# Mamba's layer norm: the mean's subtraction as two float32 matmuls, the product one piece later, three weight blocks issued earlier

**Profiler page.** One profiled execution on the slowest core, in us unless ns is written; L12 is line 12 of the kernel. 1 busy time (PEld: TensorE's weight loads), 2 busy tenths in 40 slices (PEclk: granted clock), 3 DMA queues, 4 the chain that ended last, 5 costly groups with the idle time before them and its releaser, 6 DMA issues.

```text
span 2828.2 us, 48355 instructions; the slowest of 8 cores (2810.1 to 2828.2 us)
## 1 busy us (share of the span) xinstructions
PE 2389.2 (84%) x16340; PEld 1127.4 (40%) x16340; DVE 1800.9 (64%) x1868; ACT 1819.5 (64%) x2744; POOL 1411.6 (50%) x738
## 2 busy tenths in 40 slices
PE   6657887788876888686767999999889988999999
PEld 2223333233332333232223444444656653444444
DVE  3579998999988999899997554330356663200000
ACT  2568997689975888777872753763355555744643
POOL 2468998689986899987883100200181144100000
PEclk8878998899987999898878999999989998999999
DMA  6654424443344444341214576233101121222234
GB/s 182 177 108 95 107 76 123 125 120 95 71 123 129 114 104 101 89 125 60 68 47 170 192 234 204 71 111 101 38 17 46 32 80 57 74 77 76 76 99 143
DMA packets 131808, 292.37 MB, mean 103 GB/s; under 512 B 17152, under 2 KB 25792, under 8 KB 129360
## 3 DMA queue, kind: packets, MB, share of 16 engines
q1 hardware_dynamic: 127360, 254.37, 29.6%
q0 software_dynamic: 4208, 34.90, 7.4%
HBM read 295.74 MB, written 57.90 MB: 125 GB/s over the span
## 4 chain that ended last, share of the span: by engine, by line
PE 54%; ACT 15%; DVE 15%; issue 10%; DMA 3%; POOL 2%; SPq 0%; DVEq 0%; ACTq 0%; POOLq 0%
PE ps L2098 15%; PE ps L2115 15%; DVE X L1581 11%; ACT AR L1431 8%; PE ps L2181 5%; PE ps L1153 4%; PE ps L1269 3%; PE ps L1245 2%; PE ps L2260 2%; ACT L1431 2%; PE ps L1138 1%; ACT L1415 1%; PE ps L1212 1%; DVE AR L1591 1%; PE ps L1167 1%
## 5 line engine op out<-in xcount | busy, mean ns | idle before, releaser
L1581 DVE TENSOR_TENSOR_SCAN X<-AR,ps 128x512 bf16<-128x512 f32 x1024 | 1201.5, 1245 | 66.4 <-PE ps L1245 34.5
L1037 POOL TENSOR_TENSOR AR<-X 128x2048 bf16<-128x2048 bf16 x256 | 1040.3, 4064 | 50.3 <-DVE X L1581 50.2
L1431 ACT ACTIVATE AR<-AR 128x512 f32<-128x512 f32 x1024 | 652.4, 712 | 21.6 <-DVE X L1581 20.7
L2098 PE MATMUL ps<-AR 128*128 128x512 bf16 x2048 | 448.1, 380 | 1.3 <-DVE X L1568 1.3
L1245 PE MATMUL ps<-AR 64*128 64x128 bf16 x4096 | 218.8, 230 | 268.0 <-DVE X L1581 253.6
L2115 PE MATMUL ps<-AR 128*128 128x512 bf16 x2048 | 443.0, 379 | 1.5 <-ACT AR L1960 1.5
L2060 DVE TENSOR_TENSOR X<-AR,X 128x512 f32<-128x512 f32 x64 | 43.6, 692 | 472.3 <-ACT AR L2000 472.3
L1960 ACT ACTIVATE AR<-AR 128x1024 bf16<-128x1024 bf16 x256 | 258.6, 1048 | 123.8 <-DMA AR<-w1c 68.0
L1269 PE MATMUL ps<-AR 128*128 128x512 bf16 x1024 | 307.7, 429 | 14.7 <-POOL AR L1037 14.7
L1245 PEld LDWEIGHTS ps<-AR 64*128 64x128 bf16 x4096 | 132.0, 99 | 454.7 <-issue 454.1
L2098 PEld LDWEIGHTS ps<-AR 128*128 128x128 bf16 x2048 | 200.6, 98 | 246.1 <-issue 7.2
(11 more groups left out here) (142 smaller groups left out, 2479.6 us busy)
## 6 DMA issues: line engine op xcount, KB each, us to landing
AR<-w1c SPq DMA_DIRECT2D x128, 256.0 KB, 2.7
AR<-w SPq DMA_DIRECT2D x64, 512.0 KB, 4.8
AR<-w2c SPq DMA_DIRECT2D x128, 256.0 KB, 3.4
AR<-ip_bf SPq DMA_DIRECT2D x112, 256.0 KB, 3.7
AR<-x_fm SPq DMA_DIRECT2D x80, 256.0 KB, 5.1
AR<-op_bf SPq DMA_DIRECT2D x32, 512.0 KB, 5.6
AR<-cdg SPq DMA_DIRECT2D x48, 256.0 KB, 3.5
X<-ip_pk SPq DMA_DIRECT2D x16, 512.0 KB, 6.1
```

Of the source, the lines that this page charges most:

```text
L1037: gp.e.tensor_tensor(out=flat(C.hc[J % 2]).rearrange("p (k e) -> p k e", k=2), in0=C.hh[J % 4], in1=C.cbc[q % 2][:, 2 * j:2 * j + 2, :], o ...
L1431: act.e.activation(out=C.dec[P % 4][:, n, :], in_=C.dtt[s % 2], func=AF.Exp, scale=C.av[:, c, 2 * p + n:2 * p + n + 1]).then_inc(S["act_ex ...
L1581: f = ve.e.tensor_tensor_scan(out=C.hh[J % 4][:, P % 2, n * TQ:(n + 1) * TQ], data0=C.dec[P % 4][:, n, :], data1=b[:, :, n], initial=0.0 i ...
L2098: i = pe.e.matmul(pairs[m][:, ch * 512:ch * 512 + 512], C.wu[n % NW][:, k, :], xn[ch][:, k, :], start=(k == 0), stop=(k == 7))
```

**Old kernel.**

| | us |
|---|---|
| measured, median of 3 | 2834.42 |
| measured, lowest to highest | 2831.9 to 2841.05 |
| profiled execution | 2829.7 |
| its span, slowest core | 2828.2 |
| spans of the 8 cores | 2810.1 to 2828.2 |
| VectorE busy, 500 to 1000 us (mamba) | 469.19 of 500 |
| TensorE busy, same stretch | 398.82 of 500 |
| ScalarE busy, same stretch | 394.71 of 500 |
| TensorE busy, 1580 to 1620 us (FFN) | 40.00 of 40 |

**Reference program.**

```python
x = x + mamba(layernorm(x), in_proj_w, conv_w, ...)   # the change acts here
x = x + ffn(layernorm(x), w1, b1, w2, b2)             # and at the start of this
x = x + attention(layernorm(x), Wq, ...)
x = x + ffn(layernorm(x), w1, b1, w2, b2)

def _layernorm(x, axis=-1, eps=1e-5):
    m = jnp.mean(x, axis=axis, keepdims=True)
    v = jnp.var(x, axis=axis, keepdims=True)
    return (x - m) / jnp.sqrt(v + eps)

# mamba's recurrence, h has 2048 channels x 16 states
def step(h, t):
    dc, ic, c = t
    h = dc * h + ic
    y = jnp.einsum('bdn,bn->bd', h, c)
    return (h, y)
```

**Patch.** For quarters 1 to 3, ScalarE's copy of x into the bank is replaced by a float32 matmul with the identity, followed by a second float32 matmul that adds a row of -1 times the mean's first row into the same bank; VectorE's subtraction is gone there and only its product is left. The product is planned at the start of the next item (`nx`), and the bank is held until then. Quarter 0 and the norm of x1 keep both VectorE operations. Apart from this, w1 blocks 4, 5 and 6 are issued between and behind the first two magnitude loads, ahead of the loads that end mamba, instead of by the FFN's own loop.

```diff
@@ def work(self, it):
+        if self.copied:
+            self.now.append(("nx", *self.copied[1:]))
+            self.drop(self.copied)
+            self.copied = None
...
             if 0 < it[1] < NQ:
                 self.take(it)
                 self.free("xs", self.xs[it])
-                self.drop(it)
+                self.copied = it
@@ SyncE, with the last output projection's weights
                     fetch_magnitude(sp, C, 0)
+                    fetch_block(sp, C, AHEAD)
                     fetch_magnitude(sp, C, 1)
+                    for n in range(AHEAD + 1, NW):
+                        fetch_block(sp, C, n)
@@ SyncE, load_xs
             elif old[0] == "ap":
-                sp.wait_ge("act_apc", on - 8)
+                sp.wait_ge("pe_sub", on - 8)
@@ TensorE
             elif kind == "ap" and 0 < it[1] < NQ:
-                bank(it)
+                less_mean(*it[1:])
...
+    def less_mean(q, k):
+        name = ("ap", q, k)
+        i = M.xs[name]
+        pe.wait_ge(f"m_xs{i % 4}", 16 * (i // 4 + 1))
+        b = bank(name)
+        pe.e.matmul(b, C.identf, C.xsl[i % 4], start=True, stop=False)
+        pe.wait_ge("act_mean", q + 1)
+        pe.e.matmul(b, C.minus, C.mean[0][0:1, :], start=False,
+                    stop=True).then_inc(S["pe_sub"], 1)
@@ ScalarE
-            elif kind == "ap" and 0 < it[1] < NQ:
-                to_bank(*it[1:])
...
@@ VectorE
-            elif kind == "ap" and it[1] < NQ:
+            elif kind == "nx" or kind == "ap" and it[1] == 0:
                 normalize(*it[1:])
@@ def normalize(q, k):
         if q == 0:
             x = C.x0[:, k, :]
             ve.wait_ge(f"m_x0{k}", 16)
+            ve.wait_ge("act_rstd", 2)
+            ve.e.tensor_tensor(out=x, in0=x, in1=C.mean[0],
+                               op=ALU.subtract).then_inc(S["ve_sub"], 1)
+            ve.wait_ge("ve_sub", n + 1)
         else:
             x = C.work(M.bank["ap", q, k])
-            ve.wait_ge("act_apc", n - 7)
-        ve.wait_ge("act_rstd", 2 * q + 2)
+            ve.wait_ge("pe_sub", n - 7)
+            ve.wait_ge("act_rstd", 2 * q + 2)
         if q >= 2:
             ve.wait_ge("pe_ip", M.ip["z", 16 * (q - 2) + 15] + 1)
-        ve.e.tensor_tensor(out=x, in0=x, in1=C.mean[0],
-                           op=ALU.subtract).then_inc(S["ve_sub"], 1)
-        ve.wait_ge("ve_sub", n + 1)
         ve.e.tensor_tensor(out=C.xn[q % 2][k], in0=x, in1=C.rstd[0],
                            op=ALU.mult).then_inc(S["ve_xn"], 1)
@@ SyncE, sp_ffn
-            if n > 128 * f:
+            if n > (128 if f else NW - AHEAD):
                 fetch(n + AHEAD - 1)
@@ set up by VectorE
+    ve.e.tensor_copy(out=C.identf, in_=C.idf[:, 0:128])
+    ve.e.memset(C.minus[:], -1.0)
```

More of the change, by code:

```diff
@@ L51 @@
     "pe_st", "pe_ip", "pe_xc", "pe_xp", "pe_bt", "pe_out", "pe_dt", "pe_vt",
-    "pe_inp", "pe_dd", "pe_sum",
-    "act_sq", "act_mean", "act_rstd", "act_apc", "act_xbp", "act_z", "act_xb",
+    "pe_inp", "pe_dd", "pe_sum", "pe_sub",
+    "act_sq", "act_mean", "act_rstd", "act_xbp", "act_z", "act_xb",
     "act_dtraw", "act_bcr", "act_dt", "act_vT", "act_exp",
@@ L251, in mamba_buffers @@
         self.rstd = [al([128, TQ], F32), xf[:, 2, 1, :]]
+        self.minus = al([1, 128], F32)
+        self.identf = al([128, 128], F32)
         self.py = self.bank(4)
@@ L1349, in root @@
                          scale=-0.5).then_inc(S["act_rstd"], 1)
[L1351 to L1359, removed]
     def conv_input(it):
@@ L1460, in side @@
                 variance(it[1])
-            elif kind == "ap" and it[1] < NQ:
+            elif kind == "nx" or kind == "ap" and it[1] == 0:
                 normalize(*it[1:])
-            elif kind == "ap":
+            elif kind == "ap" and it[1] >= NQ:
                 normalize_x1(*it[1:])
@@ L1509, in normalize_x1 @@
             in1=C.mean[q > NQ], op=ALU.subtract).then_inc(S["ve_sub"], 1)
-        ve.wait_ge("ve_sub", n + 1)
+        ve.wait_ge("ve_sub", n + 1 - 8 * (NQ - 1))
         ve.e.tensor_tensor(out=C.fxn[0][q - NQ][:, k, :], in0=tmp,
```

**After the run.** The edit saved 0.89% of the run time.

| | before | changed |
|---|---|---|
| median of 4 runs, us | 2837.74 | 2807.09 |
| ratio, 95% interval | | 0.9911 (0.9881 to 0.994) |
| span of the profiled execution, mean of the 8 cores, us | 2818.3 | 2792.4 |
| its slowest core, us | 2828.2 | 2802.3 |

The medians hold all four runs of each kernel; the ratio leaves out one disturbed run of each. The kernel became 0.9% faster, within 0.6 to 1.2%; the forecast was 2812 us, range 2798 to 2829.

The account below looks back on a forecast made before the run. The prediction took VectorE to bound the kernel in mamba, its scans taking 1184.9 of 1380 us. Its terms, 16.5 + 8 - 6 + 4 = 22.5 us off 2834.4, gave about 2812 us, 8 times in 10 between 2798 and 2829.

Parts of the forecast that it names:

- The subtraction, forecast as 16.5 us in line with the scans: In mamba's norms: 24 VectorE subtractions of 0.689 us, all in line with the scans, would go, saving 16.5 us.
- The idle time, forecast as half of 16.7 us: In mamba: VectorE's 16.7 us of waiting for ScalarE's copy would be halved by the product coming one item later, saving 8 us.
- TensorE, forecast as 35 us of matmuls that cost 6 us: In mamba: 48 added float32 matmuls, 35 us, would mostly fit TensorE's waits for scans; 6 us charged for new scan waits.
- The strongest way to a slower kernel: In mamba: TensorE's 35 us delay `inp` in full and its x waits (15.4 us) delay scans; 13 us slower, about 2848 us.
- The early blocks, forecast as 4 us: At the FFN's start: w1 block 4 there early would take 4 us off TensorE's 5.95 us of idle time.

**Why the sum was right and its terms were not.**

**Main cause.** The change made the kernel 0.9% faster (2807.09 against 2837.74 us, ratio 0.9911) chiefly because VectorE takes up a piece one item after it was put into the bank. The three stretches of mamba in which a norm is applied took 270.2 us before (mean of the 8 cores). With that deferral alone, copy and subtraction left where they were, they fell by 17.3 us of the 20.6 us that they fell by in the changed kernel (23.1 us in a second run of the same norm, with w1's blocks left as before), and the kernel reached a ratio of 0.993 (0.99 to 0.9959). With the matmuls alone and no deferral the same stretches grew by 11.5 us.

**The subtraction, forecast as 16.5 us in line with the scans.** It did go: VectorE is busy 16.0 us less in the norms than with the deferral alone. But its idle time rose there by 12.6 us (20.5 to 33.1), so subtracting on TensorE was worth 3.3 us on top of the deferral, or 5.8 us by the second run. This is the step that failed most: busy time taken off the bounding engine counted in full in every norm. In quarter 1, where TensorE was busy 42.2 of 74.1 us, it did count in full: VectorE's busy time fell by 5.5 us, its idle time didn't rise, and the stretch fell by 6.2 us. In quarters 2 and 3, where TensorE was already busy 78.7 of 99.7 and 58.6 of 79.1 us, VectorE's busy time fell by 5.2 and 5.3 us, and its idle time rose by 9.1 and 4.3 us.

Only a part of the new idle time is before `inp`. Of the waits with a named cause, 17.9 us with the deferral alone and 33.0 us in the changed kernel, scans that wait for `inp` rose by 5.3 us (3.6 by the second run), the waits before a piece by 4.1 us (2.3), and scans that wait for ScalarE's exponentials by 5.7 us (6.7). Together this is 15.1 us; it is 12.6 us of idle time because about 2.5 us of short gaps without a named cause are gone. That last path was in no sum. ScalarE takes z, a product of mamba's input projection, out of its bank between the exponentials and in order, and TensorE now reaches the matmuls that make this z later. The norm of quarter 2, first with the deferral alone (core 7, 484 to 584 us), then in the changed kernel (core 1, 471 to 577 us):

```profile
ACT L1390 <- PE ps L1158: 10.0, 4, 2.9
...
DVE X L1586 <- ACT AR L1436: 4.0, 2, 2.6
...
DVE X L1586 <- PE ps L1250: 1.9, 1, 1.9
```

```profile
ACT L1394 <- PE ps L1163: 28.0, 4, 12.7
...
DVE X L1591 <- ACT AR L1440: 7.7, 3, 2.6
...
DVE X L1507 <- PE ps L1215: 6.4, 2, 4.2
...
DVE X L1591 <- PE ps L1266: 4.2, 3, 2.0
```

The first line of each is ScalarE's wait for z. That the longer wait is what makes the exponentials late is read from the order of ScalarE's queue; no run took it away.

**The idle time, forecast as half of 16.7 us.** The prediction held that 15.4 of the 16.7 us that VectorE waits for the copy begin as ScalarE's wait for x, which cannot be removed but only moves, and gave the later product 8 us. That reading was wrong: the two waits are in different quarters. Of the 16.7 us, 12.4 us are in quarter 1, where ScalarE's copy never waited for x; all of the 15.4 us are in quarters 2 and 3, where VectorE waited 4.3 us for the copy. What held the copies of quarter 1 was ScalarE's own queue. The two longest of the four waits there, 5.85 and 4.30 us, stood behind the work at the turn of a step (165.16 to 172.94 us and 197.03 to 203.47 us: z, the step size and the first exponentials, with three table loads of 1.28 us, and in the first case the reciprocal root), the two of 1.14 us behind an eviction. So the later work on a piece could remove far more than half: with the deferral alone the wait fell to 5.1 us, all of it in quarter 1, and the norms fell by 17.3 us. This term was too small by half. On the mean of the cores 16.2 us of idle time vanished; 11.7 us of them were in front of the subtraction (17.0 to 5.3), and the rest is a second gain, as scans wait 2.1 us less for exponentials and 2.3 us less for `inp`. In the kernel before, the longest wait of quarter 1 and one behind an eviction:

```profile
173.69 0.70 DVE L1494 TENSOR_TENSOR ps<-ps,AR 128x512 f32<-128x512 f32 x1 [5.85 <-ACT ps L1358]
...
187.44 0.60 ACT L1422 ACTIVATE AR<-ps 128x512 bf16<-128x512 bf16 x1 [4.96 <-PE ps L1229]
...
187.94 0.60 ACT L1358 ACTIVATE ps<-AR 128x512 f32<-128x512 f32 x1
...
188.64 0.70 DVE L1494 TENSOR_TENSOR ps<-ps,AR 128x512 f32<-128x512 f32 x1 [1.14 <-ACT ps L1358]
```

The second copy itself waited for nothing, but it stood behind an unrelated eviction that waited 4.96 us for TensorE's transposes. With the deferral the same delay is there (4.33 us) and touches nothing, as VectorE works on the piece of the item before:

```profile
189.95 0.68 DVE L1499 TENSOR_TENSOR ps<-ps,AR 128x512 f32<-128x512 f32 x1
...
189.98 0.60 ACT L1427 ACTIVATE AR<-ps 128x512 bf16<-128x512 bf16 x1 [4.33 <-PE ps L1234]
190.47 0.59 ACT L1363 ACTIVATE ps<-AR 128x512 f32<-128x512 f32 x1
```

The Trainium skill, PSUM — Partial Sum Buffer, section "Engine vs sequencer instructions", says that the queues of ScalarE and VectorE are strict FIFO; the trace agrees: in the kernel before, the copy starts 0.50 us behind the eviction's start and no sooner.

**TensorE, forecast as 35 us of matmuls that cost 6 us.** The count was wrong: 48 float32 matmuls are 96 instructions, 58.4 us. The rows of the kernel before had shown it: its statistics call 40 float32 matmuls between 100 and 1480 us, and their line stands there with 80, 64 on one tile and these 16:

```profile
L1138 PE MATMUL ps<-X,AR 128*128 128x512 f32 x16 | 9.6, 683 | 0.0
```

The 6 us were charged for scans that wait for `inp`, and that size was about right, 5.3 us against the deferral alone (3.6 by the second run). As the work was nearly twice what was reckoned, that is in part luck. What was missing were the two other waits, before the pieces and for the exponentials, with which VectorE's idle time grew by 12.6 us (10.0 by the second run). The run that left the mean's matmul out, half of the added matmuls, got 7.0 us back.

The strongest way to a slower kernel was forecast as all of this work in front of `inp`. It did not come true with the deferral. Without it the norms did become 11.5 us slower, but by another way: VectorE's product waited for the second matmul, 40.7 of 64.1 us of idle time, and scans waited 5.6 us for `inp`. The last scan came 14.7 us later than before, the early blocks gave a part back, and the kernel's time can't be told from the time before (ratio 1.0002, 0.9972 to 1.0032).

**The early blocks, forecast as 4 us.** With the norm's change alone the FFN's start took 53.0 us, with both 47.9 us: 5.1 us there and 5.4 us at the end. The mechanism was the one forecast: the block no longer keeps ScalarE waiting, and TensorE's idle time before its first sum of squares fell from 5.95 to 0.94 us.

**Together.** 16.5 + 8 - 6 + 4 = 22.5 us was forecast. Measured in the stretches: 17.3 (deferral) + 3.3 (matmuls for copy and subtraction, net) + 6.0 (FFN's start, of which 5.1 shown to be the blocks) = 26.6 us, and 25.9 us in the mean span. The total came out because the deferral was undervalued by 9 us and the net gain of the exchange (16.5 - 6 = 10.5 us) overvalued by 7. That these two errors nearly cancel was luck. The split is one of two: with the matmuls already in, the deferral takes 32.1 us off the norms (281.7 to 249.6), and without it the matmuls add 11.5.

**Why quarter 2 gained nothing.** In the second and third norms output projections run between the pieces as well, and TensorE has little time left: over the second, steps 17 to 21, it is busy 95.4 of 103.6 us (79.0 of 103.7 before), in the first norm 54.7 of 67.9. The length of the second stretch then goes with TensorE's clock. In the changed kernel's trace, cores 4 and 2, the stretch of steps 17 to 21 (us, then busy us and instructions of PE, PEld, DVE, ACT and POOL, granted clock, DMA share, GB/s):

```profile
468.00:577.00 109.00, 98.05 (x568) 38.47 (x576) 88.01 (x84) 66.85 (x96) 71.47 (x39) 0.87 0.47 121
```

```profile
473.00:571.00 98.00, 88.98 (x571) 36.55 (x579) 88.01 (x85) 67.14 (x96) 71.88 (x40) 0.98 0.50 136
```

The same work on VectorE, 88.01 us, takes 109 us at a granted clock of 0.87 and 98 us at 0.98. Over the eight cores the stretch ranges from 97.7 to 109.4 us, longer where the clock is lower; before the change it ranged from 102.7 to 105.3 us at 0.85 to 0.89. With the deferral alone, and TensorE at 78.7 us, it takes 99.7 us: in quarter 2 the matmuls cost 3.9 us net (1.9 by the second run), in quarter 1 they gain 6.2 us. A full TensorE is not the whole answer, though: in the third norm it is busy 70.6 of 78.1 us, and with the matmuls that stretch still took 1.0 us less than with the deferral alone, at a mean granted clock of 0.96 against 0.86 (0.92 against 0.90 in quarter 2). The clock differs in quarter 1 as well, 0.88 with deferral and matmuls and 0.74 with either alone. How much of each stretch is the clock stays open, as no run held the clock while changing the work.

**What to carry to other kernels.**

When the bounding engine waits for a small producer on another in-order engine, first move the consumer one item later; that holds a bank longer, and here it gave 17.3 us where taking half of the pieces' VectorE time away gave 3.3 us more. Moving an operation off the bounding engine was worth its duration only where the engine that received it had time left (57% busy in quarter 1, 79 and 74% in quarters 2 and 3): compare the idle time that appears with the busy time that went, and follow the receiving engine's delay to every engine that waits for it. Before one wait is called the source of another, look whether both fall into the same stretch. Count instructions in the profile's rows, not calls in the source, before pricing a matmul, and split a stretch by stage: three repetitions of the same change gained 15.3, 0.1 and 5.2 us.

**What the runs showed of the hardware.**

- A float32 matmul of 512 columns appears as two instructions and took 1.06 us at full clock (in the changed kernel a piece's first matmul starts at 199.72 us and its second, behind it, at 200.78 us); the bf16 matmuls of w1's first blocks, also of 512 columns and at full clock, took 0.22 us each (48 in 10.52 us). That is 4.8 times. The Trainium skill, FP8 and Floating Point Precision, section "TensorE Precision Notes", gives four passes through the array for true float32; the measured ratio is somewhat more.
- The contraction length made no difference to a float32 matmul here: 694 ns an instruction with one row of weights (the mean's matmul), 689 ns with 128 rows (the identity's). Adding one broadcast row cost as much as copying a whole tile.
- At a granted clock of 0.50 (the level of 1.2 GHz; 186 to 191 us of the kernel with the product at once) each of a piece's two matmuls took 2.07 us, 4.1 us together, against 2.32 us for a pair's scans. At 1.00 (2.4 GHz; 199 to 202 us of the changed kernel) they took 2.1 us together.
